# Softmax row sums in a fused attention: the inverse moves from VectorE's reciprocal to a power on GpSimd

### What is the reference?

```python
# stage "l0a": 16 heads, 4 key heads, T = 1024
scores = jnp.einsum('bhqd,bhkd->bhqk', qw, kw) * scale + bias      # bias masks k >= q
m = jnp.max(scores, axis=-1, keepdims=True)
e = jnp.exp(scores - m)
denom = jnp.sum(e, axis=-1, keepdims=True)
p = jnp.where(denom > 0, e / jnp.where(denom > 0, denom, 1.0), 0.0)
out = jnp.einsum('bhqk,bhkd->bhqd', p, vs)
# stage "l2f" (run twice): rotary attention, 32 heads of 64, 8 key heads, causal softmax, then a mixture of experts
```

### What was edited?

GpSimd gets a constant column of -1.0, waits for the exp of its unit, raises the row sum to the power -1 with a tensor_tensor of one column, waits for that write, and multiplies as before. VectorE's reciprocal and its wait for the exp are gone.

```diff
+        self.minus1 = s.sb("minus_one", [P, 1])
...
+        self.minus_set = s.sem("minus_one_set")
...
         def step(g, s, last):
             n = s + 6
             if self.exists(n, last):
+                pool.wait_ge(self.exped, self.UNITS * g + n + 1)
+                w, at = self.blocks(n) * P, n % self.UNITS
+                self.nc.gpsimd.tensor_tensor(self.rinv[:, at:at + 1], self.rowsum[:, at:at + 1], self.minus1[:, 0:1],
+                                             ALU.pow).then_inc(self.inverted, 1)
                 pool.wait_ge(self.inverted, self.UNITS * g + n + 1)
-                w, at = self.blocks(n) * P, n % self.UNITS
                 self.nc.gpsimd.tensor_tensor(self.p[:, n % 4, 0:w], self.p[:, n % 4, 0:w],
                                              self.rinv[:, at:at + 1].to_broadcast([P, w]),
                                              ALU.mult).then_inc(self.scaled, 1)
             self.hooks.pool_step(pool, g, s, last)
+        self.nc.gpsimd.memset(self.minus1[:], -1.0).then_inc(self.minus_set, 1)
+        pool.wait_ge(self.minus_set, 1)
         self.run(pool, groups, lambda: None, step)
...
         def step(g, s, last):
-            n = s + 6
-            if self.exists(n, last):
-                dve.wait_ge(self.exped, self.UNITS * g + n + 1)
-                at = n % self.UNITS
-                nc.vector.reciprocal(self.rinv[:, at:at + 1], self.rowsum[:, at:at + 1]).then_inc(self.inverted, 1)
             maximum(g, s + 8, last)
```

### What does the profiler show before the change?

The page is one execution under the profiler, slowest core; times in us unless marked ns, Lnnn a source line. Parts: engine busy times, 40 slices in busy tenths (PEclk is TensorE's granted clock), DMA queues, the critical chain, the costliest instruction groups (busy, mean ns, idle before and its releaser), DMA issues. The chain is left out here.

```text
span 3770.1 us, 55139 instructions
## 1 busy us (share of the span) xinstructions
PE 3251.6 (86%) x16736; PEld 2534.8 (67%) x16736; DVE 2463.5 (65%) x4877; ACT 1971.1 (52%) x3957; POOL 1694.2 (45%) x1293
## 2 busy tenths in 40 slices
PE   5788698479898989988995999788889988998988
PEld 4566576148566666666883899656666666886767
DVE  4687554965577878875557565378778885555554
ACT  3787433333376767764333333277667774334333
POOL 1676221742366667752212544377666762221111
PEclk8899899889899999999998999899999999999989
DMA  2000231333201111103320000110111103332132
GB/s 76 24 31 2 77 110 61 130 103 116 62 22 28 30 30 29 27 4 122 110 80 26 1 1 1 35 33 25 26 29 32 30 7 101 109 103 93 64 98 73
DMA packets 81187, 204.07 MB, mean 54 GB/s; under 512 B 17179, under 2 KB 20379, under 8 KB 80662
## 3 DMA queue, kind: packets, MB, share of 16 engines
q1 hardware_dynamic: 80774, 200.74, 17.1%
q10 hardware_dynamic: 144, 0.07, 0.0%
HBM read 170.86 MB, written 4.69 MB: 47 GB/s over the span
## 5 line engine op out<-in xcount | busy, mean ns | idle before, releaser
L1253 POOL TENSOR_TENSOR probs<-probs,row_inverse 128x640 f32<-128x640 f32 (+7 forms) x640 | 738.9, 1159 | 485.5 <-DVE row_inverse L1279 474.3
L541 PE MATMUL psUp<-xnT_part,weights_part 128*128 128x512 f32 x3456 | 834.8, 391 | 3.3 <-DVE hidden L694 2.5
L541 PEld LDWEIGHTS psUp<-xnT_part,weights_part 128*128 128x128 f32 x3456 | 651.6, 189 | 141.6 <-POOL weights_part L515 3.3
L518 POOL TENSOR_TENSOR weights_part<-weights,weights_part 128x768 fp32r<-128x768 f32 x136 | 250.9, 1848 | 1010.9 <-ACT weights_part L597 1010.9
L1267 DVE TENSOR_REDUCE neg_max<-psS 128x1 f32<-128x640 f32 (+7 forms) x640 | 476.7, 745 | 134.4 <-PE psS L1157 133.8
L1220 ACT ACTIVATE probs<-psS,neg_max 128x640 f32<-128x640 f32 (+7 forms) x640 | 475.5, 743 | 142.5 <-DVE neg_max L1267 124.7
L1294 DVE TENSOR_TENSOR probsT_part<-psT,probsT_part 128x512 fp32r<-128x512 f32 (+1 forms) x960 | 501.9, 550 | 62.6 <-ACT probsT_part L1236 54.1
L1236 ACT ACTIVATE probsT_part<-psT 128x512 fp32r<-128x512 f32 (+1 forms) x960 | 440.7, 491 | 162.3 <-PE psT L1169 154.0
L1190 PE MATMUL psO<-probsT_part,v_parts 128*128 128x512 f32 x1440 | 441.4, 422 | 76.8 <-DVE probsT_part L1294 76.4
L1169 PE MATMUL psT<-ident,probs 128*128 128x128 f32 x2880 | 445.2, 278 | 46.5 <-DVE probsT_part L1294 44.5
L551 PE MATMUL psDown<-hidden_part,weights_part 128*128 128x512 f32 x1728 | 446.5, 395 | 32.7 <-DVE hidden_part L714 32.7
(11 more groups left out here) (315 smaller groups left out, 4842.1 us busy)
## 6 DMA issues: line engine op xcount, KB each, us to landing
gates<-gate_rows SPq DMA_DIRECT2D x136, 512.0 KB, 4.0
weights<-in_l_ffn SPq DMA_DIRECT2D x148, 384.0 KB, 4.4
qk_swapped<-qk_raw SPq DMA_DIRECT2D x384, 64.0 KB, 2.0
bc_broadcast<-bc_rows SPq DMA_DIRECT2D x32, 512.0 KB, 4.4
w_group<-in_l_wgroup SPq DMA_DIRECT2D x16, 384.0 KB, 3.2
q_whole<-q_steps SPq DMA_DIRECT2D x32, 128.0 KB
w_o_group<-in_l_wo SPq DMA_DIRECT2D x16, 256.0 KB, 2.8
rope<-in_l_rope SPq DMA_DIRECT2D x2, 1024.0 KB, 5.3
```

Source lines behind the costliest of these rows:

```text
L518: nc.gpsimd.tensor_tensor(w[1][:, j, :], wt[:, j, :], w[0][:, j, :].bitcast(F32), ALU.subtract).then_inc(w_split, 1)
L541: last = nc.tensor.matmul(psU[:, u % 2, g, :], wp[:, j, g * D + k * P:g * D + (k + 1) * P], xp[:, k, cols(half)], start=n == 0, stop=n == ...
L1253: self.nc.gpsimd.tensor_tensor(self.p[:, n % 4, 0:w], self.p[:, n % 4, 0:w], self.rinv[:, at:at + 1].to_broadcast([P, w]), ALU.mult).then_ ...
```

### How long did it take before?

| | |
|---|---|
| time, median of 3 runs | 3775.6 us (3771.44 to 3776.22) |
| span of the profiled execution | 3770.1 us |
| TensorE busy (PE) | 3251.6 us, 86% |
| VectorE busy (DVE) | 2463.5 us, 65% |
| ScalarE busy (ACT) | 1971.1 us, 52% |
| GpSimd busy (POOL) | 1694.2 us, 45% |

### What was expected?

TensorE, 88% busy in three attention stretches, was taken to wait mainly for VectorE; 20 us of removed reciprocals reach it and GpSimd's added work is hidden: 3775.6 - 20 = about 3756 us, range 3715 to 3890.

### Did it help?

About level: a run takes 0.47% more time than it did.

The changed kernel took 3789.85 us (median, 3784.84 to 3791.97) beside 3773.52 us for the kernel before: ratio 1.0047, 95% interval 1.0033 to 1.0062. It is slower by 16 us, where about 20 us less had been forecast.

What follows compares the result with a forecast made beforehand.

Steps and rivals of the forecast that it cites:

- a fifth of VectorE's 98 us of reciprocals reaches TensorE: Attention stretches: of 640 removed reciprocals of 153 ns, partly hidden in VectorE's waits for scores, 20 us were counted as gain.
- the 121 us of TensorE's waits: Attention: TensorE's remaining idle time, mainly behind VectorE's subtraction into the second part of the transposed probabilities, 76.4 + 44.5 us.
- The estimate of 0.3 us for the power and 0.1 us for the handoff: GpSimd, each of 640 units: the added power and wait take 0.4 us, which fits into its idle time.
- The idle time that this was held against, 0.55 and 0.65 us a unit: GpSimd's idle time per unit, (253 - 182) / 128 in the first stretch and (485 - 318.5) / 256 in the last.
- The break-even at a power of about 0.5 us: GpSimd: the power's duration at which gain turns to loss, not far from the estimate, so the range reaches further up.
- the rival at 1.0 us with 4075 us: A 1.0 us power makes GpSimd set the pace, 640 x (1.1 - 0.63) = 300 us more; slower in all: 0.39.
- a later product costs nothing, since it is wanted two units later: Attention: TensorE wants GpSimd's product two units later, so a somewhat later product was counted at no cost.

### Why was the prediction wrong?

The main cause is the power's duration on GpSimd. It takes 548 ns for one column, with its handoff more than GpSimd has free at the long units and after its splits for the next group: there GpSimd became the pace of TensorE's transposes, which waited 51.2 us for scaled probabilities where they had waited 0.4 us. With only the power replaced by a multiplication, all instructions and waits kept, the kernel took 3766.81 us beside 3770.05 us for the kernel before (ratio 0.9995, 0.9986 to 1.0005), and those waits were gone: the loss of 16 us goes with the power's duration. TensorE's clock is not behind it: in the three attention stretches it stood at the lower of its two levels (1.2 GHz) for 27 us in the changed kernel and for 34 us in the kernel before.

Point by point:

- **The reasoning that a fifth of VectorE's 98 us of reciprocals reaches TensorE: failed.** With neither reciprocal nor power (a constant column multiplied) the kernel took 3768.02 us beside 3770.05 us, ratio 0.9994 (0.9984 to 1.0004): the relief is 2 us, at most 6, not 20. With the one-column multiplication, VectorE's waits for scores grew from 133.8 to 171.6 us and its busy time fell by only 33 us (2463.5 to 2430.5); in the trace the records of reciprocals overlap those of their neighbours on VectorE. TensorE's waits for VectorE's second part stayed: 76.4 + 44.5 us before, 76.1 + 43.0 us in that run. VectorE stood idle behind TensorE's scores and ScalarE's first part of the transposed probabilities; the 121 us of TensorE's waits named the engine that came last, and a shorter VectorE stream did not shorten them.
- **The estimate of 0.3 us for the power and 0.1 us for the handoff, which "fits in": failed.** Measured: 0.55 and 0.08 us, 0.63 us per unit. The power costs about 0.35 us more than a one-column multiplication, which took 199 ns (190 had been worked out as the fixed part).
- **The idle time that this was held against, 0.55 and 0.65 us a unit: the second is a wrong division, and neither shows the units that count.** The window of 485 us of the last stretch holds 189 of GpSimd's 256 products:

```profile
L1253 POOL TENSOR_TENSOR probs<-probs,row_inverse x189: 400/1155/1912, 2640.3 to 3120.3; 128x512 f32<-128x512 f32 x24, 128x768 f32<-128x768 f32 x24, 128x384 f32<-128x384 f32 x24, 128x896 f32<-128x896 f32 x24
```

So 166.5 us of idle time are 0.88 us a unit there; the window of the first stretch, 253 us with 71 us of idle time, holds 125 products, 0.57 us a unit. On average 0.63 us fit into the later stretches. But GpSimd's idle time ahead of the 80 longest products, of 1024 columns, was 25.9 us in the kernel before, 0.32 us each, which is less than even the estimated 0.4 us. In the later stretches TensorE's 42 waits for probabilities come at the same three places of seven of the eight groups of 32 units, and not in every unit: at the last unit of 1024 columns (about 0.6 us), and at the first and the last unit of 640 columns (0.7 to 0.8 and 0.9 to 1.0 us), which come after GpSimd has split queries and rounded values for the next group.
- **The break-even at a power of about 0.5 us: right in its direction, partly by luck.** A slow power was named as the way to a loss, as the rival at 1.0 us with 4075 us, and a mild form of it came. But 0.5 us rests on the wrong division; with 0.57 and 0.88 us a unit the same sum gives a break-even of about 0.7 us, and at 0.55 us no loss. The loss came all the same, since GpSimd's idle time lies unevenly.
- **That a later product costs nothing, since it is wanted two units later: true of latency, not of pace.** With a constant column and the power moved behind its product, so that no product waited for it, the first attention stretch still grew by 8.3 us at GpSimd's cycle of 2.48 us (changed kernel: 8.9 us at the same cycle), and the kernel took 3823.32 us beside 3767.84 us. Without the wait for each power's write, the cycle was 2.37 us, and the kernel took 3776.95 us beside 3770.37 us. In the kernel before, TensorE starts a unit of 1024 columns every 2.31 us. Two units of lead absorb a delay, and not an engine that falls behind in unit after unit.

The loss grows steeply beyond that point: nothing with a 199 ns operation, 16 us with the power, 274 us with the power done twice (4044.74 us beside 3770.37 us, one execution; up to 50 us of it, by estimate, are TensorE's clock, at the lower level for 135 us of the three stretches where the kernel before has 34 us). The 16 us are small: the power overruns GpSimd's gaps only in a few places of each group, and TensorE's new waits in part replace old ones, since those for VectorE's second part fell from 121 to 77 us.

Open: in the two later stretches the kernel with a constant column, the power behind the product and a wait for its write in every unit lost 20.7 and 24.6 us, the changed kernel, with a wait in every unit too, 5.5 and 4.5 us. By estimate up to 8.5 and 13.7 us of the former are TensorE's clock, which fell to the lower level there after waits; what makes the rest is not shown.

### What carries over to other kernels?

Before moving an operation to an engine with idle time, divide that idle time by the units that it holds, for the longest units by themselves, and compare it with the operation's measured duration plus its handoff; here 0.57 and 0.88 us on average, but 0.32 us at the longest units, against 0.63 us. A one-column operation is not priced by its size: the same column took 199 ns as a multiplication and 548 ns as a power. And what leaves an engine is worth something only if the wait that it ends would have ended sooner: here VectorE just waited 38 us longer for its next scores.

### What did the runs show of the hardware?

VectorE's multiplication of the swapped queries by the rotation table, 128 x 512 with both inputs in SBUF, took 817 ns on average before and 1358 ns in the changed kernel; the same kind of multiplication with one input in PSUM took 689 and 688 ns. Before, then after:

```profile
L1503 DVE SCALAR_TENSOR_TENSOR rotated<-qk_swapped,rope 128x512 f32<-128x512 f32 x64 | 52.3, 817 | 1.3 <-DMA qk_swapped<-qk_raw 1.1
L1503 DVE SCALAR_TENSOR_TENSOR rotated<-psT,rope 128x512 f32<-128x512 f32 x58 | 39.9, 689 | 44.4 <-ACT qk_raw L1519 41.7 <-POOL qk_whole L1530 2.8
```

```profile
L1505 DVE SCALAR_TENSOR_TENSOR rotated<-qk_swapped,rope 128x512 f32<-128x512 f32 x64 | 86.9, 1358 | 2.1 <-DMA qk_swapped<-qk_raw 2.1
L1505 DVE SCALAR_TENSOR_TENSOR rotated<-psT,rope 128x512 f32<-128x512 f32 x58 | 39.9, 688 | 34.3 <-ACT qk_raw L1521 31.5 <-POOL qk_whole L1532 2.8
```

The Trainium skill, "SBUF — State Buffer", section "SBUF: two separate sides", says that a VectorE operation with two SBUF inputs and a GpSimd operation that reads SBUF exclude each other for a whole instruction; the longer durations fit that. No run here isolates it, and the duration does not simply follow GpSimd's load: it was 947 ns with the one-column multiplication, 909 ns without any inverse, and 1114 ns with a constant column and the power behind the product with a wait in every unit, where the kernel lost more than the changed one. It did not make the whole loss either: the first attention stretch has no such rotation and lost 8.9 us.
